# Grouped mixtures: plain turned blocks copied ahead of the rounded ones, the routing ahead of the low parts, half additions and two weight splits among the places

**Profiler page.** One profiled execution on the slowest core, in us unless ns is written; L12 is line 12 of the kernel. 1 busy time (PEld: TensorE's weight loads), 2 busy tenths in 40 slices (PEclk: granted clock), 3 DMA queues, 4 the chain that ended last, 5 costly groups with the idle time before them and its releaser, 6 DMA issues.

```text
span 1198.2 us, 16397 instructions
## 1 busy us (share of the span) xinstructions
PE 979.4 (82%) x5331; PEld 776.4 (65%) x5331; DVE 847.7 (71%) x2283; ACT 519.2 (43%) x971; POOL 244.2 (20%) x261
## 2 busy tenths in 40 slices
PE   4999999779999989999995578998289447498982
PEld 4788887546666667888874267997144444477972
DVE  6788888768888667887877777462564977784632
ACT  2777777126656646777761023453100101142541
POOL 1000000423322210000002012477200011004773
PEclk9999999879999979999996777999599788769996
DMA  5321221043231103221310022352500000032534
GB/s 151 108 88 53 70 93 48 1 132 107 80 103 58 54 1 108 88 70 60 113 38 1 0 59 50 49 99 63 167 1 0 1 1 0 1 92 38 98 76 130
DMA packets 74125, 76.35 MB, mean 64 GB/s; under 512 B 14788, under 2 KB 57192, under 8 KB 72008
## 3 DMA queue, kind: packets, MB, share of 16 engines
q1 hardware_dynamic: 69512, 65.59, 18.2%
q0 software_dynamic: 4544, 9.89, 5.1%
HBM read 56.85 MB, written 20.71 MB: 65 GB/s over the span
## 4 chain that ended last, share of the span: by engine, by line
PE 67%; DVE 16%; POOL 6%; issue 5%; ACT 3%; DMA 3%; SPq 1%; POOLq 0%; DVEq 0%; ACTq 0%
PE psum_all L802 5%; PE psum_all L804 5%; PE psum_all L803 5%; PE psum_all L789 5%; PE psum_all L791 5%; PE psum_all L790 5%; PE psum_all L1098 4%; PE psum_all L990 3%; PE psum_all L1010 3%; POOL sums L713 3%; PE psum_all L978 3%; DVE small L1355 3%; POOL big L701 2%; PE psum_all L773 2%; PE psum_all L762 2%
## 5 line engine op out<-in xcount | busy, mean ns | idle before, releaser
L1241 ACT ACTIVATE big<-psum_all,b1T 128x512 f32<-128x512 f32 x256 | 179.4, 701 | 85.1 <-PE psum_all L791 85.0
L730 POOL TENSOR_TENSOR rstd<-veps,mhalf 128x8 f32<-128x8 f32 x20 | 34.5, 1723 | 640.7 <-DVE veps L1362 640.7
L1241 ACT ACTIVATE bigr<-psum_all,b1T 128x512 fp32r<-128x512 f32 x192 | 133.7, 697 | 0.0
L1635 DVE CUSTOM_DVE_ANT_0 masked<-psum_all,mask_row 128x512 bf16<-128x512 f32 (+3 forms) x256 | 113.2, 486 | 24.6 <-PE psum_all L990 24.2
L1568 DVE TENSOR_TENSOR bigr<-big,bigr 128x512 fp32r<-128x512 f32 x192 | 120.8, 684 | 0.0
L1264 ACT ACTIVATE big<-psum_all 128x512 f32<-128x512 f32 (+1 forms) x192 | 89.0, 531 | 66.8 <-PE psum_all L978 66.2
L802 PE MATMUL psum_all<-bigr,w2h 128*128 128x512 f32 x256 | 103.4, 404 | 4.8 <-DVE bigr L1571 4.8
L789 PE MATMUL psum_all<-xTh,w1h 128*128 128x512 f32 x256 | 103.2, 403 | 0.0
L790 PE MATMUL psum_all<-xTl,w1h 128*128 128x512 f32 x256 | 102.8, 401 | 0.0
L791 PE MATMUL psum_all<-xTh,w1l 128*128 128x512 f32 x256 | 102.7, 401 | 0.0
L804 PE MATMUL psum_all<-bigr,w2l 128*128 128x512 f32 x256 | 101.2, 395 | 0.0
(11 more groups left out here) (258 smaller groups left out, 2133.2 us busy)
## 6 DMA issues: line engine op xcount, KB each, us to landing
big<-gates SPq DMA_DIRECT2D x16, 1024.0 KB, 4.7
w<-in_L_ffn_W_dram SPq DMA_DIRECT2D x32, 256.0 KB, 3.1
w<-in_L_ffn_moe_w_dram SPq DMA_DIRECT2D x30, 256.0 KB, 4.1
bigr<-qaug SPq DMA_DIRECT2D x16, 256.0 KB, 3.0
sums<-mask_row SPq DMA_DIRECT2D x4, 1024.0 KB, 8.9
big<-sums SPq DMA_DIRECT2D x16, 256.0 KB, 5.0
rows<-xn SPq DMA_DIRECT2D x8, 256.0 KB, 4.3
qaug<-xTh SPq DMA_DIRECT2D x6, 256.0 KB, 3.1
```

Source lines behind the costliest of these rows:

```text
L1241: act_of = lambda dst: A(dst, psum[h][:], ACT.Relu, bias=bias)
L1635: V.tensor_tensor_reduce(masked[:, k % 2, 0:w], psum[k % 3][:, 0:w], mask_row[:, T - w:T], 1.0, -3.0e38, ALU.add, ALU.max, mrow[n_ % 2][:, ...
```

**Timings so far.**

| What | Value |
| --- | --- |
| Median of 3 runs | 1199.82 us (1196.97 to 1204.03) |
| Profiled execution, its own time | 1200.05 us |
| Its span | 1198.2 us |
| TensorE busy | 979.4 us, 82% |
| VectorE busy | 847.7 us, 71% |
| ScalarE busy | 519.2 us, 43% |
| GpSimd busy | 244.2 us, 20% |
| Chain that ended last | PE 67%, DVE 16%, POOL 6%, issue 5%, ACT 3%, DMA 3% |
| Granted TensorE clock, mean | 0.897 of full speed |

**Task.**

```python
x = x + 0.5 * L0_ffn(layernorm(x))        # A, dense mixture
x = x + L0_attn(layernorm(x))             # B
x = x + 0.5 * L0_ffn(layernorm(x))        # C
x = x + 0.5 * L1_ffn(layernorm(x))        # D, grouped
x = x + L1_attn(layernorm(x))             # E
x = x + 0.5 * L1_ffn(layernorm(x))        # F, grouped

# L1_ffn, its second half; h is the hidden state after the attention
z = ln(h, ln2_weight, ln2_bias).reshape(-1, H)
probs = softmax(z @ router_weight)
top_p, top_i = top_k(probs, 2)
top_p = top_p / sum(top_p, -1)
# order by expert, keep the first cap = 640 of each of the 8 experts
padded_tokens = zeros.at[slot].set(z[tok_id])
act = gelu(einsum('ech,ehf->ecf', exp_in, moe_w1))
exp_out = einsum('ecf,efh->ech', act, moe_w2)
moe = zeros((N, H)).at[padded_ids].add(exp_out * padded_probs)
return h + moe
```

**Modification.** The rounded copies xTh are made after all four plain copies and counted on a semaphore of their own. In D and F the routing goes ahead of the four xTl; the half additions (x += 0.5 go) and the splits of experts 1 and 2 become steps of the list behind it. A wait on the load before is added ahead of the second weights' load.

```diff
--- before.py
+++ after.py
@@ -194,6 +194,7 @@
         s_src = sem("s_src")
         s_tps = sem("s_tps")
         s_xT = sem("s_xT")
+        s_xTh = sem("s_xTh")
         s_logit = sem("s_logit")
         s_soft = sem("s_soft")
         s_exp = sem("s_exp")
@@ -362,9 +363,12 @@
             yield "place", (DE, 1)
             yield "others", ()
             yield "all_first", (2,)
+            yield "split", (DE,)
             yield "place", (DE + 1, 0)
             yield "all_second", (1, 0)
             yield "place", (DE + 1, 1)
+            yield "half", ()
+            yield "split", (DE + 1,)
             yield "keep", ()
             for i in range(1, TB):
                 yield "all_second", (1, i)
@@ -566,6 +570,8 @@
                     u = e % 2
                     if e >= DE + 2:
                         sp.wait_ge(s_yps, EVICTS * m + evict_no[e - 2, 1] + 1)
+                    elif e >= 2:
+                        sp.wait_ge(s_sw2[u], 16 * ((E * m + e) // 2))
                     dst = w2d[e] if e < DE else w2[:, u]
                     sp.dma_start(dst, a["L1_ffn_moe_w2"][e].rearrange("(h p) c -> p h c", p=P)).then_inc(s_sw2[u], 16)
 
@@ -1181,10 +1187,10 @@
                         A(dst[:, SHIFT:WS, nw - 1], src[:, 0:SHIFT], ACT.Identity).then_inc(s_xT, 1)
                         continue
                     affine = dict(scale=lnw[:, mode:mode + 1], bias=lnw[:, mode + 1:mode + 2]) if mode in (0, 2) else {}
-                    ins = A(xT[:, g, 0:T], src, ACT.Identity, **affine)
-                    if split:
-                        ins = A(xTh[:, g], src, ACT.Identity, **affine)
-                    ins.then_inc(s_xT, 1)
+                    A(xT[:, g, 0:T], src, ACT.Identity, **affine).then_inc(s_xT, 1)
+                if split:
+                    for g in range(4):
+                        A(xTh[:, g], psum[g][:], ACT.Identity, **affine).then_inc(s_xTh, 1)
 
             def softmax(no):
                 act.wait_ge(s_soft, no + 1)
@@ -1391,7 +1397,7 @@
                 split_weights(0, 0, r, 0)
                 split_weights(0, 0, r, 1)
                 for g in range(4):
-                    dve.wait_ge(s_xT, 4 * t + g + 1)
+                    dve.wait_ge(s_xTh, 4 * no + g + 1)
                     tt(xTl[:, g], xT[:, g, 0:T], xTh[:, g].bitcast(F32), ALU.subtract).then_inc(s_xTl, 1)
                 route(0, no)
                 experts(r, last_stage)
@@ -1523,16 +1529,17 @@
                 split_first(0)
                 for e in range(1, DE):
                     split_first(e)
+                def add_half():
+                    for c in range(B):
+                        xs = x[:, TB * c:TB * c + TB]
+                        V.scalar_tensor_tensor(out=xs, in0=go[:, TB * c:TB * c + TB], scalar=0.5, in1=xs, op0=ALU.mult, op1=ALU.add).then_inc(s_half, 1)
+                    dve.wait_ge(s_half, 8 * m + 4)
+
+                route(1, no)
                 for c in range(B):
-                    xs = x[:, TB * c:TB * c + TB]
-                    V.scalar_tensor_tensor(out=xs, in0=go[:, TB * c:TB * c + TB], scalar=0.5, in1=xs, op0=ALU.mult, op1=ALU.add).then_inc(s_half, 1)
-                    dve.wait_ge(s_xT, 4 * t + c + 1)
+                    dve.wait_ge(s_xTh, 4 * no + c + 1)
                     tt(xTl[:, c], xT[:, c, 0:T], xTh[:, c].bitcast(F32), ALU.subtract).then_inc(s_xTl, 1)
-                for e in range(DE, DE + 2):
-                    split_first(e)
-                dve.wait_ge(s_half, 8 * m + 4)
-                route(1, no)
-                units = dict(bases=tables, others=others, keep=keep_tokens, place=place, all_evict=all_evict, evict=evict, low=low, split=split_first)
+                units = dict(bases=tables, others=others, half=add_half, keep=keep_tokens, place=place, all_evict=all_evict, evict=evict, low=low, split=split_first)
                 for name, args in expert_order():
                     if name in units:
                         units[name](*args)
```

**Estimate beforehand.** TensorE was taken to set the pace at the start of the grouped mixtures, fed by VectorE. Per mixture 7.7 + 3.9 = 11.6 us, 23.2 us for two, gave 1223 us, between 1212 and 1231; slower by over 0.5%: 0.90.

**After the run.** The kernel now needs 1.7% more time.

The changed kernel takes 1219.97 us (median of 4 runs, 1215.99 to 1223.18), the kernel before in the same comparison 1198.39 us (4 runs, 1192.65 to 1204.03). The ratio is 1.0172, 95% interval 1.0135 to 1.0209: slower, by about 21 us.

What follows compares the result with a forecast made beforehand.

Steps and rivals of the forecast that it cites:

- The routing before had been hidden behind the first layer of expert 0, and after would be bare: Start of each grouped mixture: xTl made only after the 7.35 us routing, so TensorE starts expert 0 7.7 us later.
- All that is made from the routing moves by the same amount: Grouped mixtures: both first layers stay ahead of the tables' product, so tables, places and gathers all move by 7.7 us.
- The half additions and one split would add 3.9 us ahead of the mask of kept tokens: Grouped mixtures: four 0.68 us additions and a 1.1 us split lengthen TensorE's existing 2.49 us wait by 3.9 us.
- the other split would fall into idle time: Grouped mixtures: the second of the two weight splits moved behind the routing falls into idle time, adding nothing.
- The two terms add and nothing behind takes them back: Each grouped mixture: 7.7 + 3.9 = 11.6 us lost, with little in experts, gathers or scatters taking it back.
- The way out that I had named: Later GpSimd chain's waits absorb the shifted start; earlier routing saves 1.5 us twice: 1197 us. Within 0.5%: 0.05; faster: 0.05.
- The sum of 23.2 us: Whole kernel: predicted loss of 11.6 us in each of the two grouped mixtures, 23.2 us for both.
- the tables' term: Grouped mixtures: the tables' product, behind both first layers, was to come 7.7 us later, like expert 0's start.
- The dense mixtures at about zero: Dense mixtures: logits come earlier and xTh later, for an effect of about zero.

**Why the prediction was right, and where its terms were off.**

The kernel became slower by about 21 us (1219.97 against 1198.39 us, ratio 1.0172) because VectorE's routing was put ahead of the low parts xTl that the first layer of expert 0 needs, and half additions with a weight split ahead of the mask of kept tokens. The first made TensorE idle for about 8.3 us in each grouped mixture, the second lengthened an existing wait from 2.5 to 6.3 us.

- The routing before had been hidden behind the first layer of expert 0, and after would be bare: right. With the xTl alone put back ahead of the routing the kernel took 1204.2 us, 15.8 us less than the changed kernel. The prediction had 7.7 us per mixture, 15.4 us in all; the traces show the first product 7.6 us later in both mixtures.
- All that is made from the routing moves by the same amount: nearly. The tables' product came 7.0 us later, not 7.7, as the two first layers took 8.0 us instead of 8.6. The mechanism was right and this term 0.7 us too large. Two things made the layers shorter. Some 0.4 us is a wait for ScalarE that the kernel before had in the middle of expert 0: its Gelus stood behind the routing's Exp and a table load, and TensorE ran out of free PSUM banks. After the change the Exp is long done when the first layer starts. In F before:

```profile
1063.38 1.28 ACT L1199 ACT_TABLE_LOAD   x1
...
1064.67 0.63 PE L850 MATMUL psum_all<-xTh,bigr 128*128 128x512 f32 x1
1064.68 1.57 ACT L1199 ACTIVATE big<-psum_all 128x512 f32<-128x512 f32 x3
...
1065.33 0.29 PEld L848 LDWEIGHTS psum_all<-xTh,bigr 128*128 128x128 f32 x1 [0.75 <-ACT big L1199]
1065.33 0.79 PE L848 MATMUL psum_all<-xTh,bigr 128*128 128x512 f32 x1
...
1065.92 0.63 PE L849 MATMUL psum_all<-xTl,bigr 128*128 128x512 f32 x1
```

  From 1064.67 to 1065.92 us two steps take 1.25 us, where two others at the low clock take 0.86. The remaining 0.2 us or so is one product fewer at the low clock. Stretches of D (core time, busy time of each engine, granted clock, DMA) before, with expert 0 starting at 723.04 us:

```profile
722.90:728.90 6.00, 5.96 (x15) 4.28 (x15) 5.14 (x18) 3.17 (x5) 0.00 (x0) 0.50 0.00 0
728.90:732.00 3.10, 3.10 (x16) 2.52 (x15) 2.12 (x8) 2.50 (x5) 0.00 (x0) 0.96 0.02 5
```

and after, with expert 0 starting at 728.39 us:

```profile
728.40:733.60 5.20, 5.20 (x12) 4.14 (x13) 1.65 (x3) 1.79 (x3) 0.00 (x0) 0.50 0.36 25
733.60:737.00 3.40, 3.40 (x19) 2.86 (x18) 0.07 (x1) 2.75 (x5) 0.00 (x0) 0.98 0.02 5
```

  Granted 0.50 is the 1.2 GHz level, 1.00 the 2.4 GHz level. Before, the clock rose about 6.1 us behind expert 0's first product, after, about 5.3 us (the 0.96 and 0.98 of the later stretches hold the end of the low level), though TensorE had been idle for 8.4 us. That the idle stretch found the clock at the low level anyway is why it cost no more than its length. The Trainium skill (TensorE: Matmul & The Clock Gate, What's actually happening) says that the default is the throttled state and activity releases it; the trace agrees, with 0.50 granted in the idle stretch and 1.00 a few us into the first layer.
- The half additions and one split would add 3.9 us ahead of the mask of kept tokens, and the other split would fall into idle time: right. TensorE's wait there went from 2.49 to 6.32 us, 3.8 us. With these steps alone moved behind the mask the kernel took 1211.5 us, 8.5 us less than the changed kernel; two times 3.8 is 7.6. The other split ran from 1094.10 to 1095.25 us in F, and VectorE's next step started 10.5 us behind the tables' product, as before (1095.22 - 1084.70; 1080.19 - 1069.68).
- The two terms add and nothing behind takes them back: right. With the xTl ahead of the routing and the half additions and split behind the mask the kernel took 1195.1 us, level with before (ratio 0.998, 0.9946 to 1.0014), and 24.8 us under the changed kernel against 15.8 + 8.5. The changed kernel's lag was 10.8 us at the mask in both mixtures, and 12.5 and 11.0 us at the last product of expert 7. The way out that I had named, the later GpSimd chain making up the shifted start, did not occur: TensorE's waits for gathered rows went from 5.4 to 5.8 us in F and from 5.0 to 6.6 us in D.
- The sum of 23.2 us against a measured 20.6 us by the ratio (0.0172 x 1198.39): the tables' term explains 1.4 us (0.7 in each mixture). The remaining 1 us or so is inside the interval, and was not chased. That the total comes so close is in part luck: in the two profiles the mixtures lost 12.5 + 11.0 = 23.5 us, with 1.6 us in D that the sum did not have, and the rest of the span was 4.8 us shorter, which no step of the prediction had either.
- The dense mixtures at about zero, and the new copy order as an innocent part: right for this kernel, as nothing is left over once the other steps are put back, but not for the copy order by itself. Put alone into the kernel before it took 1205.8 us, 6.7 us more, since the routing then starts so late that ScalarE's Exp holds up the Gelus of expert 0. That loss lies in the two grouped mixtures too (3.0 and 3.4 us at the last product of expert 7). The prediction did not look at this, and would have missed it.

Single spans mislead at this size. From D's last product to F's first turned block lie E's stage and F's grouped attention, which no edit touches; this stretch took 213.2 us before and 211.0 us after, and 211.0 to 216.6 us over all six profiled executions. What the change did is read from distances inside the mixtures and from repeated runs.

**What to carry to other kernels.**

When a long chain of small steps on VectorE is to start earlier, ask what TensorE does meanwhile: here a 7.4 us routing was free as long as the short subtractions that feed a first layer stood ahead of it. In a list that several engines walk through in order, a step is only free where no engine stands waiting for the next one; 3.8 us of additions and a split put right ahead of a step that TensorE already waits 2.5 us for are paid in full. Put behind that same step, the same work cost nothing that could be measured.

**What the runs showed of the hardware that was not expected.**

- An idle stretch of 8.3 us ahead of the first layer did not cost more than its length, as TensorE was at the 1.2 GHz level before it and behind it. The stretches of F after the change show the idle stretch, the first 12 products at the low level, and the rise:

```profile
1068.40:1076.70 8.30, 0.00 (x1) 0.02 (x1) 6.96 (x24) 1.87 (x3) 0.00 (x0) 0.50 0.00 0
1076.70:1081.90 5.20, 5.19 (x12) 4.11 (x13) 1.72 (x3) 1.79 (x3) 0.00 (x0) 0.50 0.36 25
1081.90:1085.00 3.10, 3.10 (x16) 2.55 (x15) 0.00 (x0) 2.49 (x5) 0.00 (x0) 1.00 0.00 0
```

- The longer wait at the mask of kept tokens could cost more than its length: TensorE came to it at the 2.4 GHz level (0.98 granted in the 2.4 us of the wait in F before) and left it at the 1.2 GHz level. The stretch right behind the wait, in F before and after the change:

```profile
1084.20:1087.50 3.30, 3.23 (x15) 3.23 (x16) 1.32 (x6) 0.00 (x0) 2.69 (x3) 0.50 0.31 72
```

```profile
1103.10:1109.20 6.10, 6.08 (x27) 5.98 (x28) 1.68 (x7) 0.00 (x0) 1.89 (x2) 0.50 0.32 79
```

  The low level lasted 3.3 us behind the wait of 2.5 us and 6.1 us behind the wait of 6.3 us, and the first gathered rows were turned 13.2 us behind the mask instead of 11.8. In D the low level lasted only 2.9 us behind the longer wait, and that distance was 11.7 us against 11.9: nothing was added there.
- A late function on ScalarE can stop TensorE by its place in the queue: with only the copies reordered, an Exp that waited for the routing held back Gelus whose input was ready, and TensorE idled 3.3 us in D and 3.9 us in F. In the middle of the first layer an idle stretch did cost more than its length. In D the low level went on through it and behind it, until 12.9 us behind expert 0's first product instead of 6.1:

```profile
718.50:726.00 7.50, 4.18 (x9) 2.78 (x9) 6.78 (x18) 2.23 (x4) 0.00 (x0) 0.50 0.00 0
726.00:731.30 5.30, 5.29 (x13) 4.13 (x14) 3.61 (x13) 2.73 (x5) 0.00 (x0) 0.50 0.03 4
731.30:734.00 2.70, 2.70 (x22) 2.56 (x21) 0.56 (x5) 1.20 (x2) 0.00 (x0) 0.98 0.62 43
```

  The two first layers took 13.6 us there instead of 8.7, 3.3 us of it by the stop of TensorE and the rest by more products at the low level.
